# Cross attention scores from 64-row stacks of Q and K instead of masked 32-row products

**Profile.** One profiled execution on the slowest core, in us unless ns is written; L12 is line 12 of the kernel. 1 busy time (PEld: TensorE's weight loads), 2 busy tenths in 40 slices (PEclk: granted clock), 3 DMA queues, 4 the chain that ended last, 5 costly groups with the idle time before them and its releaser, 6 DMA issues. The chain is left out here.

```text
span 991.6 us, 18768 instructions
## 1 busy us (share of the span) xinstructions
PE 910.5 (92%) x6288; PEld 738.2 (74%) x6320; DVE 691.8 (70%) x1400; ACT 501.4 (51%) x1012; POOL 506.3 (51%) x520
## 2 busy tenths in 40 slices
PE   3999999999999789999997988989999999788988
PEld 3677777777777577777776876777777777677877
DVE  4355554554454789999996776468999999876463
ACT  2333432433333477777775442337777777643422
POOL 2334413324150689898991323138999899322130
PEclk9557655655555999999999999998999999999989
DMA  8000000000001000000000200200000000000000
GB/s 278 11 13 1 13 11 1 11 0 0 1 13 79 1 3 7 5 5 5 6 6 7 88 0 0 90 1 2 6 5 5 5 5 7 8 5 22 21 21 22
DMA packets 12451, 19.61 MB, mean 20 GB/s; under 512 B 912, under 2 KB 11504, under 8 KB 11760
## 3 DMA queue, kind: packets, MB, share of 16 engines
q1 hardware_dynamic: 12400, 18.95, 5.7%
HBM read 14.77 MB, written 2.10 MB: 17 GB/s over the span
## 5 line engine op out<-in xcount | busy, mean ns | idle before, releaser
L1133 DVE TENSOR_REDUCE x_nm<-bank 128x4 bf16<-128x512 f32 x64 | 44.1, 691 | 141.0 <-PE bank L522 140.9
L871 ACT ACTIVATE y_shift<-bank 128x512 f32<-128x512 f32 x64 | 38.2, 597 | 159.3 <-PE bank L459 157.5
L1559 POOL TENSOR_TENSOR rnorm<-ss,neg_half 128x8 f32<-128x8 f32 x64 | 106.4, 1662 | 6.1 <-POOL ss L1556 1.6
L447 PE MATMUL bank<-zf_hi,ffn_hi 128*128 128x512 f32 x176 | 72.0, 409 | 18.7 <-DVE u L1422 16.8
L447 PE MATMUL bank<-att_hi,hT_hi 128*128 128x512 f32 x192 | 85.6, 446 | 2.4 <-DVE hT_lo L1089 2.3
L1497 POOL TENSOR_SCALAR rstd<-mv 128x2 f32<-128x2 f32 x16 | 3.1, 196 | 164.8 <-DVE mv L1174 83.1
L1043 ACT ACTIVATE gel<-bank,b_sb 128x512 f32<-128x512 f32 (+1 forms) x48 | 33.0, 688 | 102.6 <-PE bank L449 102.6
L1566 POOL TENSOR_TENSOR qk<-qk_a,qk_b 128x512 f32<-128x512 f32 x60 | 76.9, 1281 | 0.0
L448 PE MATMUL bank<-att_lo,hT_hi 128*128 128x512 f32 x192 | 76.7, 400 | 0.0
L449 PE MATMUL bank<-att_hi,hT_lo 128*128 128x512 f32 x192 | 76.6, 399 | 0.0
L942 ACT ACTIVATE squares<-bank 128x512 f32<-128x512 f32 x64 | 38.2, 598 | 73.9 <-PE bank L449 71.7
(11 more groups left out here) (183 smaller groups left out, 3199.8 us busy)
## 6 DMA issues: line engine op xcount, KB each, us to landing
stage<-in_wffn SPq DMA_DIRECT2D x2, 2176.0 KB, 8.8
stage<-in_watt SPq DMA_DIRECT2D x2, 2048.0 KB, 10.4
ctx_sb<-in_ctx SPq DMA_DIRECT2D x8, 256.0 KB, 2.7
out<-y_all SPq DMA_DIRECT2D x8, 256.0 KB, 2.1
y_shift<-y_all SPq DMA_DIRECT2D x32, 63.5 KB
x_all<-in_x SPq DMA_DIRECT2D x1, 1792.0 KB, 10.9
y_all<-in_wx SPq DMA_DIRECT2D x1, 1024.0 KB, 7.0
x_all<-in_x SPq DMA_DIRECT2D x1, 256.0 KB, 2.9
```

The costliest lines, as they stand in the source:

```text
L447: nc.tensor.matmul(out_ap, l_hi, r_hi, start=first, stop=False)
L871: nc.scalar.activation(x_E[n].rearrange("p i t -> p (i t)"), bank[5 + q % 2][:, :], ACT.Exp, scale=float(XD) ** -0.5).then_inc(g.xE_ready, 1)
L1133: nc.vector.tensor_reduce(x_nm[n][:, :], bank[3 + n][:, :].rearrange("p (i t) -> p i t", i=4), AX.X, ALU.max, negate=True).then_inc(g.xmax ...
L1559: nc.gpsimd.tensor_tensor(rnorm[:, n, :], ss[:, n, :], neg_half[:, 0:H], ALU.pow).then_inc(g.rnorm_ready, 1)
```

**Starting point.**

- median time: 995.54 us
- profiled execution, its span: 991.6 us
- TensorE busy (PE), whole span: 910.5 us, 92%
- VectorE (DVE), ScalarE (ACT), GpSimd (POOL) busy: 691.8, 501.4, 506.3 us
- DMA, whole span: 19.61 MB, mean 20 GB/s
- VectorE maximum of a quad, 128x512 (64 of them): 691 ns each
- ScalarE exponential of a quad, 128x512 (64 of them): 597 ns each
- first quad of the first pair starts on TensorE: 24.90 us
- issue of one DMA by SyncE, most of the first ones: 0.43 us

**Task.**

```python
z = layernorm(x)
Q, K, V = z @ Wq.T + bq, ctx @ Wk.T + bk, ctx @ Wv.T + bv     # (16, 128, 256) each
# 16 heads of 16 features
score = einsum('bhqd,bhkd->bhqk', Q, K) / sqrt(16)
x = x + softmax(score) @ V  -> heads joined, @ Wo.T + bo
x = x + ffn(layernorm(x))    # two layers: local attention, 8 heads of 64, and a gated MLP
```

**Change tried.** Q and K are each split into high and low as they leave PSUM, and both parts are stored to a scratch tensor in DRAM and loaded back so that a head's 16 features stand in four blocks of 16 rows: Q as (high, low, high, low), K as (high, high, low, low). One matmul over these 64 rows holds all four terms. Two heads lie in rows 0 to 63 and 64 to 127. The masked copies go away. Heads are now taken eight at a time (an octet, two PSUM banks), four octets in a pair; the guess is now the same four-term product. The float16 copy is a second exponential from PSUM, and the subtraction moves from VectorE to GpSimd. Projections run two pairs ahead of the scores instead of one, loops over pairs are unrolled, and the local attention starts after the cross attention has ended.

```diff
+        def store_split(h, n, hi, lo, s_lo, s_stored):        # SyncE
+            sp.wait_ge(s_lo, h + 1)
+            for i, t in enumerate((hi, lo)):
+                sp.dma_start(scratch[n, h, i], f(t[:, :, :, :]).rearrange("p c b t -> p (c b t)")).then_inc(s_stored, 16)
+        def load_stack(h, n, stack, terms, s_stored, s_stacked):
+            sp.wait_ge(s_stored, (h + 1) * 32)
+            for e in range(2):
+                for k, i in enumerate(terms):
+                    rows = slice(64 * e + XD * k, 64 * e + XD * (k + 1))
+                    sp.dma_start(f(stack[h % 2][rows, :, :, :]).rearrange("p k b t -> p (k b t)"),
+                                 scratch[n, h, i][64 * e:64 * e + 64, :].rearrange("(d s) n -> d (s n)", s=4)
+                                 ).then_inc(s_stacked, 16)
+        for h in range(PAIRS):
+            store_split(h, 0, Q_hi, Q_lo, g.Q_lo_ready, g.q_stored)
+            store_split(h, 1, K_hi, K_lo, g.K_lo_ready, g.k_stored)
...
+            wait(sp, g.xscores_ready, (h - 1) * OPP)
+            load_stack(h, 0, q_stack, (0, 1, 0, 1), g.q_stored, g.q_stacked)
+            load_stack(h, 1, k_stack, (0, 0, 1, 1), g.k_stored, g.k_stacked)
...
-        def x_guess(p, q):
...
-            for c in range(C2):
-                last = nc.tensor.matmul(v[:, c, :], Q_hi[p.slot][rows, c, b, :],
-                                        KM_hi[p.slot][rows, c, b, :, :], start=True, stop=True)
+        def stack_of(stack, p, o, e, s):
+            return stack[p % 2][64 * e:64 * e + 64, s * C2 + o % 2, o // 2, :]
+        def x_guess(i):
+            p, o = i // OPP, i % OPP
+            if o == 0:
+                pe.wait_ge(g.q_stacked, 128 * (p + 1))
+                pe.wait_ge(g.k_stacked, 128 * (p + 1))
+            wait(pe, g.xmax_ready, i)
+            for s in range(4):
+                for e in range(2):
+                    last = nc.tensor.matmul(bank[e][:, s * P:(s + 1) * P], stack_of(q_stack, p, o, e, s),
+                                            stack_of(k_stack, p, o, e, s), start=True, stop=True)
             last.then_inc(g.xguess_ready, 1)
-        def x_scores(p, q):
...
-            for c in range(C2):
-                last = scores_less_max(
-                    v[:, c, :, :], K_hi[p.slot][rows, c, b, :], K_lo[p.slot][rows, c, b, :],
-                    QM_hi[p.slot][rows, c, b, :, :], QM_lo[p.slot][rows, c, b, :, :], x_nm[n][:, 2 * c:2 * c + 2])
+        def x_scores(i):
+            p, o = i // OPP, i % OPP
+            pe.wait_ge(g.xmax_ready, i + 1)
+            wait(pe, g.xE_ready, i)
+            for s in range(4):
+                for e in range(2):
+                    nc.tensor.matmul(bank[2 + e][:, s * P:(s + 1) * P], stack_of(k_stack, p, o, e, s),
+                                     stack_of(q_stack, p, o, e, s), start=s == 0, stop=False, skip_group_check=True)
+            for s in range(4):
+                for e in range(2):
+                    j = 4 * e + s
+                    last = nc.tensor.matmul(bank[2 + e][:, s * P:(s + 1) * P], broadcast(x_nm[:, j:j + 1], [P, P]),
+                                            ident_bf[:, :], start=False, stop=s == 3, skip_group_check=True)
             last.then_inc(g.xscores_ready, 1)
...
         def x_step(p):                                         # TensorE
+            h, t = p + LEAD, p - 1
+            heads, tails, here = h < PAIRS, 0 <= t < PAIRS, 0 <= p < PAIRS
+            for o in range(OPP):
+                i = p * OPP + o
+                if -1 <= i < PAIRS * OPP - 1:
+                    x_guess(i + 1)
                 if here:
+                    x_scores(i)
+                if heads and o == 0:
+                    project_z(h)
+                if heads and o == 1:
+                    project_q(h)
+                    project_k(h)
+                if heads and o == 2:
+                    project_v(h)
+                if tails and o == 2:
+                    x_transpose_o(t)
+                if tails and o == 3:
+                    x_output(t)
+                if 0 <= i - 1 < PAIRS * OPP:
+                    x_weighted(i - 1)
...
-            nc.scalar.activation(x_E[n].rearrange("p i t -> p (i t)"), bank[5 + q % 2][:, :], ACT.Exp,
+        def x_exp(i):                                          # ScalarE
+            n = i % 2
+            act.wait_ge(g.xscores_ready, i + 1)
+            wait(act, g.xPV_ready, i - 1)
+            nc.scalar.activation(x_p1[n][:, :, :].rearrange("p (e s) t -> p e (s t)", e=2), banks[:, 2:4, :], ACT.Exp,
+                                 scale=float(XD) ** -0.5).then_inc(g.xp1_ready, 1)
+            wait(act, g.xp2_ready, i - 1)
+            nc.scalar.activation(x_E[n].rearrange("p (e s) t -> p e (s t)", e=2), banks[:, 2:4, :], ACT.Exp,
                                  scale=float(XD) ** -0.5).then_inc(g.xE_ready, 1)
-            copy(x_p1[n][:, :, :], x_E[n]).then_inc(g.xp1_ready, 1)
...
-            sub(x_p2[n][:, :, :], x_E[n], x_p1[n][:, :, :]).then_inc(g.xp2_ready, 1)       # VectorE
+        def x_p2_part(i):                                      # GpSimd
+            n = i % 2
+            pool.wait_ge(g.xE_ready, i + 1)
+            wait(pool, g.xPV_ready, i - 1)
+            nc.gpsimd.tensor_tensor(x_p2[n][:, :, :], x_E[n], x_p1[n][:, :, :], ALU.subtract).then_inc(g.xp2_ready, 1)
...
+        pool.wait_ge(g.xout_ready, PAIRS)
+        for t in qm_buffers:
+            last = nc.gpsimd.memset(f(t[:, :, :, :]), 0.0)
```

More of the change, by code:

```diff
@@ L19 @@
 PAIRS = B // 2
-QPB = 4
-QPP = 2 * QPB
+OCT = 8
+OPP = 4
+LEAD = 2
+VSLOTS = 3
 WQKV = C2 * 3 * INNER
@@ L127, in __init__ @@
         self.y_ready = sem("y_ready")
+        self.q_stored = sem("q_stored")
+        self.k_stored = sem("k_stored")
+        self.q_stacked = sem("q_stacked")
+        self.k_stacked = sem("k_stacked")
         self.xguess_ready = sem("xguess_ready")
@@ L274, in sx @@
         return sb(name, shape, dt, held_x)
[L277 to L290, removed]
     ctx_sb = [sx(f"ctx_sb{i}", [P, 2, D]) for i in range(2)]
     z_sb = sx("z_sb", [P, 2, D])
+    x_O = sx("x_O", [P, 2, D])
+    xOT_hi, xOT_lo = (sx(n, [P, C2, 2, P], f32r) for n in ("xOT_hi", "xOT_lo"))
+    x_nm = sx("x_nm", [P, OCT], bf16)
+    x_rinv = sx("x_rinv", [P, XH])
+    x_E = [y_shift[:, OCT * i:OCT * (i + 1), :] for i in range(2)]
+    x_p1 = [sx(f"x_p1{i}", [P, OCT, P], fp16) for i in range(2)]
+    x_p2 = [sx(f"x_p2{i}", [P, OCT, P], fp16) for i in range(2)]
+    V_hi = [sx(f"V_hi{i}", [P, 2, XH, XD + 1], fp16) for i in range(VSLOTS)]
+    V_lo = [sx(f"V_lo{i}", [P, 2, XH, XD + 1], fp16) for i in range(VSLOTS)]
+    q_stack = [sx(f"q_stack{i}", [P, 4 * C2, 2, P], f32r) for i in range(2)]
+    k_stack = [sx(f"k_stack{i}", [P, 4 * C2, 2, P], f32r) for i in range(2)]
     zT_hi, zT_lo = (sx(n, [P, C2, 2, P], f32r) for n in ("zT_hi", "zT_lo"))
     cT_hi, cT_lo = (sx(n, [P, C2, 2, P], f32r) for n in ("cT_hi", "cT_lo"))
-    q32, k32 = sx("q32", [P, C2, 2, P]), sx("k32", [P, C2, 2, P])
-    q_lo = sx("q_lo", [P, C2, 2, P])
-    x_p2 = [sx(f"x_p2{i}", [P, 4, P], fp16) for i in range(4)]
+    Q_hi, Q_lo = (sx(n, [P, C2, 2, P], f32r) for n in ("Q_hi", "Q_lo"))
+    K_hi, K_lo = (sx(n, [P, C2, 2, P], f32r) for n in ("K_hi", "K_lo"))
     held_x.close()
@@ L350, in program @@
     held_f.close()
-    bank = [held.enter_context(nc.psum_tensor(f"bank{i}", [P, 512], fp32)) for i in range(8)]
+    banks = held.enter_context(nc.psum_tensor("banks", [P, 8, 512], fp32))
+    bank = [banks[:, i, :] for i in range(8)]
     g = Signals(sem)
@@ L415, in _ @@
         sp.dma_start(stage[:, 0:WATT], watt[0]).then_inc(g.watt_loaded, 16)
[L418 to L422, removed]
+        def store_split(h, n, hi, lo, s_lo, s_stored):
[13 more added lines that the diff above has]
+            store_split(h, 1, K_hi, K_lo, g.K_lo_ready, g.k_stored)
+            if h + 2 < PAIRS:
+                sp.wait_ge(g.cT_ready, h + 1)
+                sp.dma_start(ctx_sb[h % 2][:, :, :], ctx_dram[:, 2 * h + 4:2 * h + 6, :]
+                             ).then_inc((g.ctx0_loaded, g.ctx1_loaded)[h % 2], 16)
+            wait(sp, g.xscores_ready, (h - 1) * OPP)
+            load_stack(h, 0, q_stack, (0, 1, 0, 1), g.q_stored, g.q_stacked)
+            load_stack(h, 1, k_stack, (0, 0, 1, 1), g.k_stored, g.k_stacked)
         for l in range(DEPTH):
@@ L462, in project_z @@
         def project_z(h):
[L463 to L467, removed]
+            pe.wait_ge(g.z_ready, h + 1)
+            wait(pe, g.K_lo_ready, h)
+            wait(pe, g.x_ready, h - 3)
+            v = bank[5][:, :].rearrange("p (c b t) -> p c b t", c=C2, b=2)
             for b in range(2):
@@ L471, in project_z, with project_qk @@
             last.then_inc(g.zT_ready, 1)
-            pe.wait_ge((g.ctx0_loaded, g.ctx1_loaded)[h.slot], h.half(16, 16))
-            wait(pe, g.V_lo_ready, h.times(1))
-            v = bank[1][:, :].rearrange("p (c b t) -> p c b t", c=C2, b=2)
```

(198 more changed lines are left out.)

225 lines of the change are left out of this document (24 added, 201 removed).

**Forecast.** The prediction took TensorE, never idle in the cross attention, as the bound, with a floor from the other engines. 995 us less 102 saved over eight pairs plus 22 given back made 915 us, range 850 to 1000.

**Outcome.** The kernel now needs 9.5% less time.

The changed kernel takes 899.5 us in the median of six runs (898.48 to 903.75), the kernel before 996.0 us in the runs beside them. The ratio is 0.905, 95% interval 0.901 to 0.909: 96.5 us less.

The account below looks back on a forecast made before the run.

Parts of the forecast that it names:

- TensorE bounds the stage: Cross attention: TensorE is never idle, at a granted clock of 0.57, and a pair costs 38.8 us.
- The price of a narrow matmul: Guess and scores: 128-column fp32r matmuls priced like float32 transposes, 122 ns each at the fast clock, 7.8 us for 64.
- overlap of the two row halves: Guess and scores: 64 narrow matmuls cost less than 7.8 us if the two row halves overlap.
- The clock rises: Cross attention: with full or paired rows the clock is mostly at 2.4 GHz, as in the local attention, where it is 1.00.
- 26 us a pair: Cross attention: a pair takes 26 us instead of 38.8, so eight pairs save 102 us.
- The rest of TensorE's work: Cross attention, per pair: half of the 11 us and of the weighted sums' share, with bf16 products, 12 us at the fast clock.
- the 6 us for waits and slow clock: Cross attention, per pair: some waits and slow clock were allowed for in taking 26 us.
- The floor of 20 us from the other engines: Cross attention: two exponentials and a GpSimd subtraction of 2.5 us chain to about 5 us an octet, 20 us a pair.
- 22 us given back: Both ends of the cross attention: about 12 us at the start and about 10 us at the local attention's start are lost.
- The start: Before the first guess: the DRAM round trip with twenty DMA issues at 0.43 us costs about 12 us.
- The junction to the local attention: End of the cross attention: the local attention's start, no longer interleaved, costs about 10 us.

Follow-up runs that it names:

- another run with the same DMAs: The changed kernel with both score products doing the four heads of rows 0 to 63 first, then rows 64 to 127, not alternating: 903.1 us, ratio 0.910.

**Why the prediction was right, and which terms were off.**

**Main cause.** The change makes the kernel 96.5 us faster because it takes the old score products off TensorE, which set the pace in the cross attention (busy for 70.0 of 70 us): for eight heads of one sequence, sixteen products of 256 columns and 32 rows give way to sixteen of 128 columns, and with them goes part of the slow clock. Two runs show the two sides. Putting every new score product in twice cost 33.5 us, 65 ns for each of 512: time of products on TensorE is what is paid for. Running the old kernel with its products over all 128 rows, nothing else changed, lifted the clock from 0.57 to 1.00 and took 129 us off: the old form, 32-row products between products of 128 rows, kept TensorE mostly at 1.2 GHz. Of the 1.63 us that the guess and scores of four heads got shorter the clock made 1.00 to 1.18, by the order in which one takes them, and the stalls between 32 and 128 rows the rest. Whether the few rows or the many changes hold the clock down is not shown.

**How the two share it**, worked out from the windows of 95 to 165 us. A pair of sequences took 38.8 us at clock 0.57, always busy: 22.1 us of work at full clock. It now takes 22.0 us, 89% busy, at 0.79: 15.5 us of work. At the old clock that work would take 27.2 us, so 11.6 us of a pair come from less work; the clock gives another 7.6 us; the gaps give back 2.4. Taken the other way round, clock first, the clock gives 10.8 us and less work 8.4, so which of the two is larger depends on the order; both are needed. This split is an estimate from the traces and was not run.

**TensorE bounds the stage: right in the main.** The always busy engine shows it for the kernel before, the doubled products for the one after, where TensorE was busy 89% of the time.

**The price of a narrow matmul: too high by two.** The prediction took 122 ns from the transpose of 128 float32 columns, the nearest row, 7.8 us a pair. The matmul of 128 fp32r columns took 62 ns at the fast clock and 114 at the slow one, so 64 cost 4.0 us at the fast clock. It hoped for overlap of the two row halves as a way below 122 ns; with the halves one after the other the price was the same, so they gain nothing.

**The clock rises: right in direction, the reason not borne out.** It was expected "mostly" at 2.4 GHz because rows are full or paired. The clock came to 0.79 in the middle of the stage, 0.75 over all of it and 0.50 in its last 35 us, and with only 32 rows of each stack it stayed at 0.79. What holds it below 1.00 are in part the pauses: with the four waits of 2.08 us for the residual addition removed it was 0.92. Two accounts fit the old kernel over 128 rows (1.00) and the new one over 32 (0.79). Either products of 32 rows hold the clock down where there is much of them (guess and scores took 24 of 38.8 us in the old kernel, the narrow products 4 to 7 of 22 in the new one), or the many changes of rows do, six for four heads before and two for eight heads after. No run varied either alone.

**26 us a pair: too long, 22.0 measured.** The term that was off is the price above, 7.8 us where 4.0 was measured. The rest of TensorE's work, put at 12 us, comes to 11.5 (15.5 less 4.0, an estimate), and the 6 us for waits and slow clock to 6.5 (22.0 less 15.5). The floor of 20 us from the other engines was also too high: 2.14 us for a subtraction of 1024 columns, where 2.5 was expected, and two exponentials of 1.02 us make a chain of 4.2 us for eight heads, 17 us a pair. So the eight pairs saved 122.5 us instead of 102.

**22 us given back: too little, 36.7 measured.** The start cost 18.6 us instead of 12 (15.5 in another run with the same DMAs), because the sum had 8.6 us for the issue of twenty DMAs and only 3.4 for their transfer: the DMA engines were at a share of 1.00 from 25.6 to 43.5 us while moving 155 GB/s, and moving the 2 MB weight load behind the first stacks gained nothing. The junction to the local attention cost 18.1 us instead of 10: a bare chain, held up for 3.9 us by memsets on GpSimd. The two errors, 20 us too little saved and 15 us too little given back, nearly cancel. That is luck, and 915 us against 899.5 looks better than its terms were.

**What to carry to other kernels.**

Before counting matmuls, look at the granted clock of the stage: a TensorE that is busy all the time at 0.57 loses 43% of its time to the clock, and one run with the same instructions over 128 rows, though its results are useless, prices that. Operands padded with zeros to more rows may therefore be worth a trial before a round trip through DRAM (it was not tried here in a form that keeps the result). When work is taken off a saturated engine, add up what the new form serialises at both ends of the stage (here 36.7 us of 122.5) and what transfer, not only what issue, its DMAs need.

**What the runs showed of the hardware.**

- The granted clock of an always busy TensorE was 0.57 with score products of 32 rows and 256 columns between products of 128 rows, and 1.00 with all of them over 128 rows; 129 us of 994 hung on that. Of the 1.63 us that the guess and scores of four heads got shorter, 1.00 to 1.18 were the clock, the rest the stalls between 32 and 128 rows. Few rows and frequent changes of rows were not parted. In the changed kernel 32 or 64 rows made no difference (0.79).
- In the changed kernel TensorE had four waits of 2.08 us, ending at 91.63, 112.51, 134.94 and 158.01 us, and each time the granted clock fell to its slow level within the wait or at most 2.0 us after it; without these waits the clock from 95 to 165 us was 0.92 instead of 0.79. It also fell at a wait of 2.01 us (66 us) and at one of 0.75 (179 us).
- An fp32r matmul of 128 columns took 62 ns at the fast clock and 114 at the slow one in the mean of eight, and 56 and 107 ns once the first two had started, while a transpose of 128 float32 columns took 122 ns at the fast clock. With 32 instead of 64 rows eight took the same 0.50 us at the fast clock. The Trainium skill, page TensorE: Matmul & The Clock Gate, section "Wait — 56ns, not 53.3ns?", gives 55.6 ns and 106.7 ns from start to start for 128 columns. The trace agrees for fp32r with 56 and 107 ns; the mean of eight lies 7 ns above it.
- Products in different row halves gained nothing here: eight took 0.50 us alternating and 0.50 us in blocks. Alternating, two start 3 ns apart and the next two 0.11 us later, as long as two one after the other. The same page, section "Part 3: Packing small matmuls — row/col tiling", says that matmuls in different row groups run concurrently. For fp32r products of 64 rows and 128 columns these runs show no gain from it; the measurement decides.
- With sixteen loads of 128 KB from DRAM into 16 partitions each, and the stores of the next pair behind them, the DMA engines were at a share of 1.00 while 155 GB/s were moved (25.6 to 43.5 us), where the inputs of the first 25 us came in at 305 GB/s and a share of 0.90.
